# Expert matmuls placed inside the activation bursts of layer 0, and a causal self-attention that leaves out masked blocks

### What is the reference?

```python
# layer 0
x = _layernorm(x + _attn(x, x, x, ..., causal=True), ln1_g, ln1_b)
x = _layernorm(x + _attn(x, encoder_output, encoder_output, ..., False), ln2_g, ln2_b)
x = _layernorm(x + _moe(x, ...), ln3_g, ln3_b)

def _attn(...):
    scores = jnp.einsum('bqhd,bkhd->bhqk', Q, Kp) / jnp.sqrt(jnp.float32(HD))
    if causal:
        scores = jnp.where(jnp.tril(jnp.ones((Sq, Sk), bool)), scores, -jnp.inf)
    o = jnp.einsum('bhqk,bkhd->bqhd', jax.nn.softmax(scores, axis=-1), V)
    ...
def _moe(...):      # the kernel computes all experts, as here
    h = jax.nn.gelu(jnp.einsum('td,edf->etf', xf, w1) + b1[:, None, :], approximate=False)
    eo = jnp.einsum('etf,efd->etd', h, w2) + b2[:, None, :]
    out = jnp.einsum('etd,te->td', eo, combine)
```

### What does the change do?

In layer 0 the experts come in pairs. Before, the four first steps of a pair were one piece, and the two second steps were placed among attention beats. After, a piece is: first steps of expert e, second step of e - 1, first steps of e + 1, second step of e; the last second step stands alone. The causal self-attention of layer 0 computes three blocks of 128x128 for a head instead of four, adds the mask to the two blocks on the diagonal alone, and takes maxima, exponentials and sums over the three blocks.

```diff
             for e in range(0, count, 2):
-                out.append(self.hidden(l, p, e) + self.hidden(l, p, e + 1))
+                piece = self.hidden(l, p, e)
+                if e:
+                    piece += self.expert_out(l, p, e - 1)
+                    piece += self.load_expert(l, e + 1, 1)
+                piece += self.hidden(l, p, e + 1)
                 for one in (e, e + 1):
-                    out += self.load_expert(l, one + 2, 0) if one + 2 < count else []
-                for one in (e, e + 1):
-                    out += self.expert_out(l, p, one)
-                    out += self.load_expert(l, one + 2, 1) if one + 2 < count else []
+                    piece += self.load_expert(l, one + 2, 0) if one + 2 < count else []
+                piece += self.expert_out(l, p, e)
+                piece += self.load_expert(l, e + 2, 1) if e + 2 < count else []
+                out.append(piece)
+            out += self.expert_out(l, p, count - 1)
...
+QUERY_BLOCKS = (((0, 0, 0, P), (P, 0, P, P), (P, P, 2 * P, P)), ((0, 0, 0, S), (P, 0, S, S)))
+KEY_BLOCKS = (((0, 0, 0, P), (0, P, P, P), (P, P, 2 * P, P)), ((0, 0, 0, S), (P, 0, S, S)))
...
+def diagonal(ap):
+
+    blocks = ap.rearrange("p (a b) -> p a b", b=P)
+    return blocks[:, 0::blocks.shape[1] - 1, :]
...
                 for h in range(2):
-                    pe.matmul(tile[:, h * BANK:(h + 1) * BANK], T["ident_b"][:], mask, start=True, stop=False)
+                    if y.l:
+                        pe.matmul(tile[:, h * BANK:(h + 1) * BANK], T["ident_b"][:], mask, start=True, stop=False)
+                    else:
+                        pe.matmul(diagonal(tile[:, h * BANK:h * BANK + 3 * P]), T["ident_b"][:], diagonal(mask),
+                                  start=True, stop=False)
...
-                pe.matmul(T["a"][y.slot][:], T["ident_b"][:], mask, start=True, stop=False)
-            for half in range(2):
-                some = slice(half * P, (half + 1) * P)
+                if y.l:
+                    pe.matmul(T["a"][y.slot][:], T["ident_b"][:], mask, start=True, stop=False)
+                else:
+                    pe.matmul(diagonal(T["a"][y.slot][:, 0:3 * P]), T["ident_b"][:], diagonal(mask), start=True,
+                              stop=False)
+            blocks = len(QUERY_BLOCKS[x.l])
+            for n in range(blocks):
                 for y in maxima:
+                    q0, k0, c0, cn = QUERY_BLOCKS[y.l][n]
                     for h in range(2):
                         rows = head_rows(y.j + h, ROWS)
-                        last = pe.matmul(tile[:, h * BANK + half * S:h * BANK + (half + 1) * S],
-                                         T["qs"][rows, y.g, some], T["ks"][rows, y.g, :], start=False, stop=half == 1)
+                        last = pe.matmul(tile[:, h * BANK + c0:h * BANK + c0 + cn], T["qs"][rows, y.g, q0:q0 + P],
+                                         T["ks"][rows, y.g, k0:k0 + cn], start=False, stop=n == blocks - 1)
...
                 for y in scores:
+                    k0, q0, c0, cn = KEY_BLOCKS[y.l][n]
                     rows = head_rows(y.j, ROWS + 1)
-                    last = pe.matmul(T["a"][y.slot][:, half * S:(half + 1) * S], T["ks"][rows, y.g, some],
-                                     T["qs"][rows, y.g, :], start=False, stop=half == 1)
+                    last = pe.matmul(T["a"][y.slot][:, c0:c0 + cn], T["ks"][rows, y.g, k0:k0 + P],
+                                     T["qs"][rows, y.g, q0:q0 + cn], start=False, stop=n == blocks - 1)
...
-                    last = pe.matmul(tile[HP * j:HP * j + HP, 0:S], T["vs"][:, v0:v0 + HP],
-                                     T["probs_s"][:, j, kt * S:(kt + 1) * S], start=kt == 0, stop=kt == QT - 1)
+                    q0 = P if kt and not x.l else 0
+                    last = pe.matmul(tile[HP * j:HP * j + HP, q0:S], T["vs"][:, v0:v0 + HP],
+                                     T["probs_s"][:, j, kt * S:kt * S + S - q0], start=kt == 0, stop=kt == QT - 1)
...
+                both = tile[:].rearrange("p (h k) -> p h k", h=2)
+                dve.tensor_reduce(maxima[:, x.j:x.j + 2, 0, MROW], both[:, :, 0:P], AX, ALU.max, negate=True)
+                dve.tensor_reduce(maxima[:, x.j:x.j + 2, 1, MROW], both[:, :, P:3 * P], AX, ALU.max,
+                                  negate=True).then_inc(M["d_read"], 1)
...
-            act.activation(T["probs_s"][:, x.j, :], tile[:], ACT.Exp, scale=SCALE).then_inc(M["a_read"], 1)
+            n = QT * S if x.l else 3 * P
+            act.activation(T["probs_s"][:, x.j, 0:n], tile[:, 0:n], ACT.Exp, scale=SCALE).then_inc(M["a_read"], 1)
```

More of the change, by code:

```diff
@@ L606, in tensor_program @@
                 mask = (T["mself_k"] if y.l else T["causal_k"])[:].rearrange("p a b -> p (a b)")
-                pe.matmul(T["a"][y.slot][:], T["ident_b"][:], mask, start=True, stop=False)
-            for half in range(2):
-                some = slice(half * P, (half + 1) * P)
+                if y.l:
[5 more added lines that the diff above has]
+            for n in range(blocks):
                 for y in maxima:
+                    q0, k0, c0, cn = QUERY_BLOCKS[y.l][n]
                     for h in range(2):
                         rows = head_rows(y.j + h, ROWS)
-                        last = pe.matmul(tile[:, h * BANK + half * S:h * BANK + (half + 1) * S],
-                                         T["qs"][rows, y.g, some], T["ks"][rows, y.g, :], start=False, stop=half == 1)
-                    if half == 1:
+                        last = pe.matmul(tile[:, h * BANK + c0:h * BANK + c0 + cn], T["qs"][rows, y.g, q0:q0 + P],
+                                         T["ks"][rows, y.g, k0:k0 + cn], start=False, stop=n == blocks - 1)
+                    if n == blocks - 1:
                         last.then_inc(M["d_made"], 1)
                 for y in scores:
+                    k0, q0, c0, cn = KEY_BLOCKS[y.l][n]
                     rows = head_rows(y.j, ROWS + 1)
-                    last = pe.matmul(T["a"][y.slot][:, half * S:(half + 1) * S], T["ks"][rows, y.g, some],
-                                     T["qs"][rows, y.g, :], start=False, stop=half == 1)
-                    if half == 1:
+                    last = pe.matmul(T["a"][y.slot][:, c0:c0 + cn], T["ks"][rows, y.g, k0:k0 + P],
+                                     T["qs"][rows, y.g, q0:q0 + cn], start=False, stop=n == blocks - 1)
+                    if n == blocks - 1:
                         last.then_inc(M["a_made"], 1)
@@ L795, in vector_program @@
             maxima = T["nm_s"][:].rearrange("p q (j r) -> p j q r", j=HG)
-            dve.tensor_reduce(maxima[:, x.j:x.j + 2, :, MROW], tile[:].rearrange("p (h q k) -> p h q k", h=2, q=QT),
-                              AX, ALU.max, negate=True).then_inc(M["d_read"], 1)
+            if x.l:
+                dve.tensor_reduce(maxima[:, x.j:x.j + 2, :, MROW], tile[:].rearrange("p (h q k) -> p h q k", h=2, q=QT),
+                                  AX, ALU.max, negate=True).then_inc(M["d_read"], 1)
+            else:
+                both = tile[:].rearrange("p (h k) -> p h k", h=2)
+                dve.tensor_reduce(maxima[:, x.j:x.j + 2, 0, MROW], both[:, :, 0:P], AX, ALU.max, negate=True)
+                dve.tensor_reduce(maxima[:, x.j:x.j + 2, 1, MROW], both[:, :, P:3 * P], AX, ALU.max,
+                                  negate=True).then_inc(M["d_read"], 1)
         elif x.kind in ("NS", "NC"):
```

### What does the profiler show before the change?

How to read it: one execution, slowest core, us unless ns; L and a number is a source line. 1 busy time by engine, 2 the same in 40 slices (tenths; PEclk the granted TensorE clock), 3 DMA queues, 4 the chain that set the end, 5 groups by cost and what they waited for, 6 DMA issues and landing times.

```text
span 5728.3 us, 101447 instructions
## 1 busy us (share of the span) xinstructions
PE 5172.3 (90%) x41312; PEld 2859.7 (50%) x41312; DVE 3500.2 (61%) x6335; ACT 2781.6 (49%) x5505; POOL 640.9 (11%) x660
## 2 busy tenths in 40 slices
PE   5888888888888888888899999999999999999999
PEld 2455445555445554445444455444555445554456
DVE  4665555555555555555556666666666666666664
ACT  1565455554555555555544444444444444444444
POOL 1111111101111101111011110101101011010100
PEclk7799888888888888888889999999999999999999
DMA  2122112221112211112222222222222222222221
GB/s 56 32 47 51 40 37 51 51 46 48 38 40 55 51 43 47 35 46 66 66 60 61 72 75 62 74 64 67 76 63 76 64 71 69 66 79 56 68 52 61
DMA packets 167977, 326.98 MB, mean 57 GB/s; under 512 B 25656, under 2 KB 76624, under 8 KB 167520
## 3 DMA queue, kind: packets, MB, share of 16 engines
q1 hardware_dynamic: 167520, 320.49, 22.6%
HBM read 237.40 MB, written 4.19 MB: 42 GB/s over the span
## 4 chain that ended last, share of the span: by engine, by line
PE 43%; DVE 4%; ACT 1%; POOL 1%; issue 1%; SPq 0%; DMA 0%; DVEq 0%
PE sums L695 8%; PE a L657 8%; PE d L771 5%; PE a L665 5%; PE a L759 5%; PE d L679 3%; DVE d L810 2%; PE d L733 1%; PE d L580 1%; PE a L607 1%; PE d L727 1%; PE d L600 1%; PE a L640 1%; PE d L613 1%; PE d L631 1%
## 5 line engine op out<-in xcount | busy, mean ns | idle before, releaser
L966 ACT ACTIVATE probs_c<-a 128x512 f32<-128x512 f32 (+1 forms) x3584 | 1834.0, 563 | 2329.6 <-PE a L665 2327.2
L803 DVE TENSOR_REDUCE chunk_max<-d 128x2 f32<-128x808 f32 x1024 | 1005.4, 998 | 621.7 <-PE d L679 618.5
L810 DVE CUSTOM_DVE_ANT_0 d<-d,mcross_q 128x808 f32<-128x808 f32 x1024 | 1023.1, 1012 | 506.7 <-PE d L679 504.0
L695 PE MATMUL sums<-probs_c,vc 128*32 128x256 f32 x13312 | 1154.9, 421 | 13.0 <-PEq L1233 12.9
L679 PE MATMUL d<-kc,qc 24*128 24x404 f32 x4096 | 1095.0, 442 | 27.8 <-DVE chunk_max L803 9.3
L665 PE MATMUL a<-qc,kc 25*128 25x256 f32 (+1 forms) x6656 | 948.1, 346 | 177.0 <-ACT probs_c L966 146.1
L665 PEld LDWEIGHTS a<-qc,kc 25*128 25x128 f32 (+1 forms) x6656 | 557.4, 191 | 902.1 <-issue 440.2
L771 PE MATMUL d<-w_back,hidden 128*128 128x128 f32 x4352 | 617.9, 301 | 32.3 <-DVE chunk_max L810 26.7
L771 PEld LDWEIGHTS d<-w_back,hidden 128*128 128x128 f32 x4352 | 570.0, 211 | 94.2 <-DVE chunk_max L810 35.7
L657 PE MATMUL a<-mcross_k,ident_b 128*128 128x512 bf16 (+1 forms) x1792 | 549.1, 378 | 14.8 <-ACT probs_c L966 14.8
L759 PE MATMUL a<-xT_e,w_in 128*128 128x256 f32 x2176 | 534.2, 390 | 19.9 <-ACT hidden L985 19.9
(11 more groups left out here) (157 smaller groups left out, 4635.9 us busy)
## 6 DMA issues: line engine op xcount, KB each, us to landing
w_in<-in_experts SPq DMA_DIRECT2D x272, 256.0 KB, 2.8
w_back<-in_experts SPq DMA_DIRECT2D x272, 256.0 KB, 3.1
kc<-k_hi SPq DMA_DIRECT2D x1024, 50.0 KB
ctxT<-in_ctxT SPq DMA_DIRECT2D x32, 800.5 KB, 5.7
kc<-k_lo SPq DMA_DIRECT2D x512, 50.0 KB
mask_words<-in_mcross SPq DMA_DIRECT2D x32, 800.5 KB
mask_words<-in_mcrossT SPq DMA_DIRECT2D x32, 768.0 KB
out_x<-xe SPq DMA_DIRECT2D x32, 128.0 KB, 1.8
```

Of the source, the lines that this page charges most:

```text
L695: last = pe.matmul(acc[HP * j:HP * j + HP, :], T["vc"][x.p][0:x.kn, v0:v0 + HP], probs_of(T, x)[0:x.kn, j, half:half + S], start=x.j == 0, ...
L803: done = dve.tensor_reduce(T["chunk_max"][:, x.g % 2, x.i, x.j:x.j + 2, x.c], tile[:].rearrange("p (h n) -> p h n", h=2)[:, :, 0:CHUNK], A ...
L810: done = dve.tensor_tensor_reduce(both, both, mask, 1.0, -3e38, ALU.add, ALU.max, T["chunk_max"][:, x.g % 2, x.i, x.j, x.c:x.c + 1])
L966: act.activation(probs_of(T, x)[0:x.kn, x.j, 0:n], tile[0:x.kn, 0:n], ACT.Exp, scale=SCALE).then_inc(M["a_read"], 1)
```

### How long did it take before?

| | |
|---|---|
| median of 3 runs | 5684.33 us (5668.9 to 5712.68) |
| the profiled execution's own time | 5729.6 us |
| its span in the profile | 5728.3 us |
| TensorE (PE) busy | 5172.3 us, 90% |
| VectorE (DVE) busy | 3500.2 us, 61% |
| ScalarE (ACT) busy | 2781.6 us, 49% |
| GpSimd (POOL) busy | 640.9 us, 11% |
| mean granted TensorE clock | 0.908 |

### What did the forecast say?

Layer 0 was taken as bound by the matrix engine, its waits and the low clock that goes with them. From 5684 us, less 60 (burst), 35 (causal part) and 20 (clock), came 5569 us; predicted 5570 us, range 5470 to 5660.

### Did it help?

The kernel now needs 2.5% less time.

The changed kernel takes 5547.92 us (median of 4 runs, 5526.27 to 5557.96) against 5682.61 us of the kernel before (median of 4 runs, 5668.9 to 5712.68): ratio 0.9751, 95% interval 0.9702 to 0.9799.

What follows compares the result with a forecast made beforehand.

Steps and rivals of the forecast that it cites:

- The burst, 60 us: Layer 0's expert pairs: second matmuls inside the burst cover both table loads, shortening the scores' waits for exponentials; 60 us gained.
- the 99 us of waits: Scores' waits for exponentials in layer 0, 99 us; the forecast's starting point for counting 60 us.
- The causal part, 35 us: Layer 0's self-attention: half the mask matmuls dropped, exponentials and maxima shorter, nothing from score matmuls; 35 us gained.
- from matrix work to time: Layer 0's self-attention: dropped halves of mask matmuls save 80 us at most; with shorter exponentials and maxima, 35 us counted.
- The clock, 20 us: Layer 0: fewer waits raise the clock from 0.85 to 0.86, worth about 28 us; 20 us counted.
- The way to the other side: Bunched attention beats wait for exponentials and chunk maxima; clock 0.80 costs 149 us, time about 5740 us; slower by over 1%: 0.06.

Runs made afterwards that it cites:

- the first comparison: The changed kernel against the kernel before, each the median of 4 runs: 5547.92 us against 5682.61 us, ratio 0.9751.
- the whole change: The changed kernel, new expert order and causal self-attention in layer 0, against the kernel before; run again on another chip: 5523.38 us, ratio 0.9914.
- the burst alone: Only the experts' order of layer 0 changed against the kernel before, self-attention as before: 5498.43 us (0.979), on another chip 5499.54 us (0.9868).
- run 12: A count, not a label: the unchanged kernel before, run 12 times on one chip, took 5556.7 us at clock 0.943 and 5694.04 at 0.915.
- the causal part alone: Only the causal self-attention of layer 0 changed against the kernel before, experts in the old order: 5637.65 us, ratio 1.0061.

### Why the prediction came out right, and which of its steps did not

The forecast was 5570 us, in a range of 5470 to 5660 us, as the sum of three gains: 60 us from the expert bursts, 35 us from the causal self-attention, 20 us from a better clock. The measured time is 5547.92 us, 0.9751 of the kernel before. The total was right. Of the three steps one was right.

**Main cause.** Of the 135 us (5682.61 - 5547.92) the changed program itself is worth 46 us: so much lies between the two kernels on one chip where the kernel before ran at a clock near 0.941 (5569.74 and 5523.38 us). The other 88 us or so are mostly the kernel before at a low clock: in the first comparison it took 113 us more than on that chip, the changed kernel 25 us more. The 46 us are the gain of the expert bursts, less what the causal part costs. The new order puts ScalarE's Gelus and its two table loads of 1.28 us under matrix work. With the new order of the experts alone the kernel took 5498.43 us on one chip (0.979 of the kernel before, 0.9719 to 0.9862) and 5499.54 us on another (0.9868, 0.9837 to 0.9898), which is 24 us less than the whole change took there, 5523.38 us. With the old order but Tanh in place of Gelu, so that no table had to be loaded, it took 5481.31 us (0.9774, 0.9703 to 0.9844). So the loads are what the new order hides.

**The burst, 60 us: right.** Over layer 0, TensorE's waits for exponentials of the cross-attention fell from 143.9 to 96.8 us with the new order alone, the longest from 1.5 to 0.9 us, and the waits of the first matmuls for a slot behind the Gelus from 18.5 us to nothing. Some other waits grew: all idle time of a round (the work of one sequence) fell from 22.9 to 19.3 us, 58 us in 16 rounds. On the chip where the kernel before ran at a clock near 0.941 and the burst alone near 0.934, the times differ by 70 us (5569.74 - 5499.54); the kernel before has no trace at that clock, so where these 70 us lie is not shown. The forecast got there by a number of another place: it started from the 99 us of waits on the key tiles of 128, which with the whole change still are 90.0 us, and left out the last tile of 65 keys, where 44.5 us became 6.7 us. That 60 us came out is in part luck.

**The causal part, 35 us: wrong, in sign too.** On top of the burst it cost those 24 us. Alone it took 5637.65 us, 0.6% more than the kernel before on that chip (ratio 1.0061, 1.0023 to 1.0099), though 45 us less than the kernel before in the first comparison, at its low clock. The step that failed is the one from matrix work to time. The work is gone: in a round of the trace before, the masks took 5.8 + 6.1 us, the scores 4.6 + 4.6 us and the sums over values 6.0 us; after, 3.6 + 4.6, 5.1 + 5.1 and 3.9 + 2.1 us, which is 2.7 us less a round. Nor is TensorE idle for longer: 18.1 us of a round with the whole change, 19.3 us with the burst alone. What takes the time back is the clock: over the 50 us of the round that hold most of the self-attention it is 0.69 with the whole change and 0.93 with the burst alone, and the rounds take 160.44 us at 0.86 and 157.02 us at 0.91. When the dropped mask columns were put back into the whole change, as matmuls whose results change nothing, the clock there was 0.90 and the kernel took 5496.66 us (0.9864, 0.9835 to 0.9892) against 5523.38 us (0.9914, 0.9883 to 0.9945) on the same chip. More matmuls made it faster, so it is the clock that takes the causal part's gain, and more.

By which step the dropped columns lower the clock is not shown. In the beat where VectorE sets when the tile comes free, a mask matmul of half the columns waits 0.75 us where the whole one waits 0.59 us, and two waits later, 0.77 and 0.60 us, the clock falls. But the kernel before, with whole masks, lost its clock at the same place behind waits of 0.58, 0.77 and 0.60 us, and the burst alone kept it behind 0.59, 0.76 and 0.59 us. The Trainium skill ("TensorE: Matmul & The Clock Gate", A second HAM failure mode: psum-queue depth-cycling) tells of a kernel whose clock goes up and down because the engine pauses briefly and often between groups of matmuls, while the matmuls themselves are as quick as ever at full clock. This trace agrees in what is seen, a clock that falls among pauses of 0.60 to 0.77 us and eight sum matmuls that take 0.64 us at 2.4 GHz and 1.08 us at 1.2 GHz; that the pauses are the reason no run here shows.

**The clock, 20 us: sized from the wrong thing.** The forecast let layer 0 go from 0.85 to 0.86 because waits become fewer, and the traces do show 0.85 and 0.86. But fewer waits did not bring a higher clock: on one chip the kernel before ran near 0.941, the burst alone, which by the traces is idle for less (19.3 against 22.9 us a round), near 0.934, and the whole change (18.1 us) near 0.915. And the clock is no small correction to the waits. The unchanged kernel before, run 12 times on one chip, took 5556.7 us at a mean clock of 0.943 and 5694.04 at 0.915, and 5746.74 us at 0.906 on another chip: 190 us with no change to the program. In the first comparison it stood at 0.908 in its profile, close to the 0.911 of the changed kernel; only so do the two come to lie 135 us apart. Against the kernel before near 0.941 the change gives 46 us, less than the burst alone. That the forecast's total was met is luck: the causal gain that didn't come was made up by a kernel before that ran at a low clock.

**The way to the other side.** The forecast named beats that, without second matmuls between them, wait more for exponentials and chunk maxima until the clock falls to 0.80. With the new order alone the waits for exponentials became more in number, 292 against 263, but shorter, 96.8 us in all against 143.9, and the clock of layer 0 was 0.90. With the causal part it was 0.86.

**What stays open.** Why the kernel before gets 0.908 in some executions and 0.943 in others was not found; no run here changes it on purpose. How the dropped mask columns lower the clock is open too, and why the changed kernel has a higher one without table loads. Nor was it tried whether the shorter exponentials and maxima have a part in the causal part's low clock: only the mask columns were put back, and they brought the time back to that of the burst alone.

### What carries over to other kernels?

Where ScalarE must change tables inside a stream of exponentials, give the matrix engine work of its own behind the last matmul that ScalarE waits for, long enough to cover the load back; here one expert's second matmuls (1.95 us) and the sum matmuls behind them covered a load of 1.28 us. Matrix work that was dropped from beats in which the engine waits for others bought nothing here, and cost clock: look at which wait ends last there and at the granted clock of that stretch before counting columns as time. And give the granted clock with each time: two executions of the same program differed here by 177 us on one chip (5569.31 and 5746.74 us), more than the change.

### What did the hardware show that was not expected?

Adding 32 matmuls of 256 columns, whose results change nothing, to each round of layer 0 took the kernel from 5523.38 to 5496.66 us, and its mean clock from about 0.915 to 0.926.

Rounds that execute the same instructions repeat to some hundredths of a microsecond, and then differ by whole steps with the clock: 153.63 or 157.02 us in the burst alone (0.94 and 0.91), 164.19 or 172.49 us in the causal part alone (0.88 and 0.83), with ScalarE and VectorE busy equally long.

At the start of the self-attention, with the same matmuls and nearly the same waits of TensorE, the clock fell to 1.2 GHz in the kernel before (0.58, 0.77 and 0.60 us) and stayed at 2.4 GHz with the new order of the experts alone (0.59, 0.76 and 0.59 us); over the 50 us that hold most of it the clock is 0.74 and 0.93.
